# Attention with routed experts: stack loads by head group, row maxima 24 steps ahead

## The diff under test

The maxima of a step are those 24 steps ahead instead of 32, so a body takes the last eight of its own batch and the first 24 of the next. The three score buffers rotate by a running step number and no longer start anew in each body. SyncE issues the stack loads one head group (two loads) at a time: group 0 after the parts are stored, groups 1, 2 and 3 in the next body after its steps 4, 13 and 20 have their scores. The transposes of the maxima move from steps 1 and 23 to steps 9 and 25, with VectorE's negation, GpSimd's splits and the row transfers; the transposes of x and the q projection move from steps 5 and 9 to 1 and 5, and the choice of experts moves later by about four steps.

```diff
+LAG = 24
...
+            def maximum_at(b, s):
+                m = b.c * STEPS + s + LAG
+                return m if 0 <= m < B * STEPS else None
+
+            def exp_bank(b, s):
+                return score_ps[2 * (b.c * STEPS + s) % 3]
+
+            def max_bank(b, s):
+                return score_ps[s % 2] if b.c < 0 else score_ps[(2 * (b.c * STEPS + s) + 1) % 3]
...
@@ TensorE, misc: the work of one step on misc_ps (waits gathered in emptied)
-                            if s == 1 and cur:
-                                wait(pe, S["red_done"], b.count(STEPS, STEPS))
...
-                                max_transpose(1)
...
+                            if s == 9 and cur:
+                                pe.wait_ge(S["red_done"], b.count(STEPS, STEPS))
+                                emptied(s)
+                                max_transpose(1)
...
-                            if s == 23 and nxt:
...
+                            if s == 25 and nxt:
                                 pe.wait_ge(S["red_done"], n1.count(STEPS, STEPS // 2))
...
@@ TensorE, scores and maxima
-                            if s == 0:
-                                wait(pe, S["red_done"], b.count(STEPS, STEPS))
-                            elif s == 1:
-                                wait(pe, S["exp_done"], b.count(STEPS, 0))
-                            elif nxt:
-                                wait(pe, S["red_done"], n1.count(STEPS, s - 1))
-                            elif s == 2:
-                                wait(pe, S["red_done"], b.count(STEPS, STEPS - 1))
-                            else:
-                                wait(pe, S["exp_done"], b.count(STEPS, s - 2))
+                            at_step = b.c * STEPS + s
+                            if at_step == 0:
+                                pe.wait_ge(S["red_done"], LAG)
+                            elif at_step > 1 and at_step - 2 + LAG < B * STEPS:
+                                pe.wait_ge(S["red_done"], at_step - 1 + LAG)
+                            elif at_step > 1:
+                                pe.wait_ge(S["exp_done"], at_step - 2)
...
-                                last = nc.tensor.matmul(score_ps[2 * s % 3][:, a, :], k_stack[b.parity][at, c, kb * P:(kb + 1) * P],
+                                last = nc.tensor.matmul(exp_bank(b, s)[:, a, :], k_stack[b.parity][at, c, kb * P:(kb + 1) * P],
...
-                            c, g = divmod(s, QT)
-                            if s % GROUP == 0:
-                                pe.wait_ge(stack_loaded[s // GROUP], n1.count(LOADS, LOADS))
-                            if not cur:
-                                wait(pe, S["red_done"], n1.count(STEPS, s - 1))
-                            elif s == 0:
-                                wait(pe, S["red_done"], b.count(STEPS, STEPS if not prev else STEPS - 1))
+                            n, m = Batch(0, maximum_at(b, s) // STEPS), maximum_at(b, s) % STEPS
+                            c, g = divmod(m, QT)
+                            if m % GROUP == 0:
+                                pe.wait_ge(stack_loaded[m // GROUP], n.count(LOADS, LOADS))
+                            at_step = b.c * STEPS + s
+                            if at_step < 0:
+                                wait(pe, S["red_done"], at_step + LAG - 1)
+                            elif at_step == 0:
+                                pe.wait_ge(S["red_done"], LAG)
                             else:
-                                wait(pe, S["exp_done"], b.count(STEPS, s))
+                                pe.wait_ge(S["exp_done"], at_step)
                             for a in range(2):
                                 at = slice(a * ROWS, (a + 1) * ROWS)
-                                last = nc.tensor.matmul(score_ps[(2 * s + 1) % 3 if cur else s % 2][:, a, :], q_stack[n1.parity][at, c, g * P:(g + 1) * P],
-                                                        k_stack[n1.parity][at, c, :], start=True, stop=True, tile_position=(a * ROWS, 0))
+                                last = nc.tensor.matmul(max_bank(b, s)[:, a, :], q_stack[n.parity][at, c, g * P:(g + 1) * P],
+                                                        k_stack[n.parity][at, c, :], start=True, stop=True, tile_position=(a * ROWS, 0))
...
-                            if nxt:
+                            if maximum_at(b, s) is not None:
                                 maxima(s)
...
@@ VectorE
-                            if s == 2 and cur:
+                            if s == 10 and cur:
                                 neg(b, 1)
-                            if s <= 8 and prev2:
-                                for k in (2 * s + 4, 2 * s + 5):
+                            if s == 0 and prev2:
+                                choose(p2, 0)
+                                choose(p2, 1)
+                            if 3 <= s <= 12 and prev2:
+                                if s == 3:
+                                    dve.wait_ge(S["exps_sb"], p2.count(1, 1))
+                                for k in (2 * s - 4, 2 * s - 3):
                                     if k <= 20:
                                         choose(p2, k)
...
-                            if s == 24 and nxt:
+                            if s == 26 and nxt:
                                 neg(n1, 0)
-                            if s == 28 and prev:
-                                choose(p1, 0)
-                                choose(p1, 1)
                             if s == 30 and cur:
                                 y_normalise(b, 2)
-                            if s == 31 and prev:
-                                dve.wait_ge(S["exps_sb"], p1.count(1, 1))
-                                choose(p1, 2)
-                                choose(p1, 3)
...
-                            if nxt:
-                                dve.wait_ge(S["sm_done"], n1.count(STEPS, s + 1))
-                                if s % (STEPS // 2) == 0:
-                                    wait(dve, S["maxt_done"], b.count(2, s // (STEPS // 2) + 1))
-                                nc.vector.tensor_reduce(row_max[:, s // (STEPS // 2), :, s % (STEPS // 2)],
-                                                        score_ps[(2 * s + 1) % 3 if cur else s % 2][:, :, :], AX.X, ALU.max).then_inc(S["red_done"], 1)
+                            if maximum_at(b, s) is not None:
+                                n, m = Batch(0, maximum_at(b, s) // STEPS), maximum_at(b, s) % STEPS
+                                dve.wait_ge(S["sm_done"], n.count(STEPS, m + 1))
+                                if m % (STEPS // 2) == 0:
+                                    wait(dve, S["maxt_done"], (n + -1).count(2, m // (STEPS // 2) + 1))
+                                nc.vector.tensor_reduce(row_max[:, m // (STEPS // 2), :, m % (STEPS // 2)],
+                                                        max_bank(b, s)[:, :, :], AX.X, ALU.max).then_inc(S["red_done"], 1)
...
@@ GpSimd
-                        if cur:
-                            split_max(b, 1)
...
                         if proj and not is_first(b):
                             split_q(nc.gpsimd, pool, n2)
+                        if cur:
+                            split_max(b, 1)
...
-                        if nxt:
-                            split_max(n1, 0)
-                        if prev2:
-                            for w in range(2):
-                                for t in range(QT):
+                        for w in range(2):
+                            for t in range(QT):
+                                if prev2:
                                     nc.gpsimd.indirect_dma_start(
                                         routed_d, bass.IndirectOffsetOnAxis(ap=slot_i[p2.parity][:, w, t:t + 1], axis=0),
                                         rows[p2.parity][w][:, t, :], None).then_inc(scattered[p2.parity], 16)
+                                if w == 0 and t == 2 and nxt:
+                                    split_max(n1, 0)
...
@@ SyncE
-                        if nxt:
-                            wait(sp, S["sm_done"], b.count(STEPS, STEPS))
-                            stacks(n1, HG - 1)
                         if cur:
                             wait(sp, S["xbo_ready"], p1.count(1, 0))
                             sp.dma_start(x_res[b.parity][:, :, :], tokens(x_rows, b)).then_inc(xres_loaded[b.parity], 16)
-                            max_rows(b, 1)
+                        if nxt:
+                            wait(sp, S["st_done"], b.count(STEPS, GROUP // 2) if cur else 0)
+                            stacks(n1, 1)
+                        if nxt and not cur:
+                            stacks(n1, 2)
+                            stacks(n1, 3)
                         if proj:
-
-
                             sp.wait_ge(S["split_done"], n2.count(2, 1))
```

(107 more changed lines are left out.)

## What the kernel has to compute

```python
B, T, D, H, hd, rank, E, HID = 16, 512, 128, 16, 8, 8, 8, 512

def attention(x):
    q, k, v = ((x @ W.T + b).reshape(B, T, H, hd).transpose(0, 2, 1, 3) for W, b in ...)
    zq, zk, zv = q @ V, k @ V, v @ V
    att = softmax(einsum('bhqr,bhkr->bhqk', zq, zk) / sqrt(rank))
    y = einsum('bhqk,bhkr->bhqr', att, zv) @ U.T
    return y.transpose(0, 2, 1, 3).reshape(B, T, D) @ Wo.T + bo

def experts(x):                      # two of eight experts for every token
    probs = softmax(x @ gate_w.T)
    scores, idx = top_k(probs, 2);  scores /= scores.sum(-1)
    h = relu(einsum('td,ehd->teh', x, w1) + b1)
    return sum over the two chosen e of scores * (h[e] @ w2[e].T + b2[e])

x = layernorm(x + attention(x))
x = layernorm(x + experts(x))
```

## Baseline

| what | value |
|---|---|
| time, median of 3 runs | 1325.03 us (1323.18 to 1327.8) |
| profiled execution, its own time and its span | 1322.48 us, 1320.3 us |
| busy: TensorE, VectorE, ScalarE, GpSimd | 1076.7, 1015.0, 895.0, 582.3 us |
| mean granted TensorE clock | 0.928 |
| VectorE, 512 reductions of row maxima | 614.3 us busy, 1217 ns each, 138.4 us idle before them |
| ScalarE, 512 exponentials | 519.9 us busy, 1024 ns each, 233.0 us idle before them |
| TensorE, scores and maxima | 207.5 and 209.4 us busy, 54.0 and 105.2 us idle before them |
| window 344 to 345 us | granted clock 0.50, DMA share 0.99, no work on TensorE, VectorE, ScalarE |
| window 414 to 430 us | granted clock 1.00, DMA share 0.01, VectorE 15.34 of 16 us |

### Its profile

How to read it: one execution, slowest core, us unless ns; L and a number is a source line. 1 busy time by engine, 2 the same in 40 slices (tenths; PEclk the granted TensorE clock), 3 DMA queues, 4 the chain that set the end, 5 groups by cost and what they waited for, 6 DMA issues and landing times. The chain is left out here.

```text
span 1320.3 us, 24700 instructions
## 1 busy us (share of the span) xinstructions
PE 1076.7 (82%) x7709; PEld 511.2 (39%) x7709; DVE 1015.0 (77%) x2339; ACT 895.0 (68%) x1113; POOL 582.3 (44%) x780
## 2 busy tenths in 40 slices
PE   3478998879797797979789797977753999999977
PEld 1132222222132221213222222212223999999962
DVE  2588898879797796969789797887235888888855
ACT  1057787668586675858567676766833999999937
POOL 1123415344343533434353343522324777777745
PEclk9999999889798988989899898989966999999989
DMA  2832232341313324131332413220002222222236
GB/s 71 260 114 68 86 106 76 92 119 48 105 51 96 114 57 121 48 100 51 96 103 68 121 49 98 61 78 26 16 11 66 72 68 71 68 70 69 67 132 272
DMA packets 108789, 114.30 MB, mean 87 GB/s; under 512 B 19816, under 2 KB 82066, under 8 KB 108704
## 3 DMA queue, kind: packets, MB, share of 16 engines
q1 hardware_dynamic: 99104, 92.10, 24.9%
q0 software_dynamic: 8448, 16.93, 3.7%
q10 hardware_dynamic: 1152, 4.19, 0.8%
HBM read 64.45 MB, written 48.44 MB: 86 GB/s over the span
## 5 line engine op out<-in xcount | busy, mean ns | idle before, releaser
L853 DVE TENSOR_REDUCE row_max<-score_ps 128x2 f32<-128x1024 f32 x512 | 614.3, 1217 | 138.4 <-PE score_ps L594 83.3
L687 ACT ACTIVATE probs<-score_ps 128x1024 f32<-128x1024 f32 x512 | 519.9, 1024 | 233.0 <-PE score_ps L578 144.9
L556 PE MATMUL av_ps<-probs,v_one 128*9 128x512 f32 x2048 | 290.2, 641 | 11.5 <-ACT probs L687 8.5
L594 PE MATMUL score_ps<-k_stack,q_stack 64*128 64x512 bf16 x1024 | 209.4, 407 | 105.2 <-issue 52.0
L578 PE MATMUL score_ps<-q_stack,k_stack 64*128 64x512 bf16 x1024 | 207.5, 403 | 54.0 <-DVE row_max L853 48.3
L578 PEld LDWEIGHTS score_ps<-q_stack,k_stack 64*128 64x128 bf16 x1024 | 49.0, 93 | 360.3 <-DVE row_max L853 204.2
L1140 ACT ACTIVATE w_cur<-experts 128x1156 f32 x136 | 158.4, 1167 | 42.2 <-PEq L414 22.4
L1236 POOL DMA_INDIRECT y_d<-y_out,place x136 | 136.8, 1006 | 43.6 <-issue 43.6
L388 POOL TENSOR_TENSOR max_parts<-neg_max,zeros 32x128 bf16<-32x128 f32 x32 | 14.2, 445 | 299.5 <-DVE neg_max L700 299.5
L923 POOL DMA_INDIRECT routed_d<-rows,slot_i x128 | 124.8, 975 | 47.8 <-issue 39.4
L1097 PE MATMUL up_ps<-xt_sb,w_cur 128*128 128x128 f32 x1088 | 145.3, 277 | 0.0
(11 more groups left out here) (191 smaller groups left out, 1180.6 us busy)
## 6 DMA issues: line engine op xcount, KB each, us to landing
k_stack<-k_stack_d SPq DMA_DIRECT2D x64, 256.0 KB, 3.3
q_stack<-q_stack_d SPq DMA_DIRECT2D x64, 256.0 KB, 4.1
x_rows_sb<-routed_d SPq DMA_DIRECT2D x136, 65.0 KB
q_stack_d<-q_parts SPq DMA_DIRECT2D x32, 192.0 KB, 2.8
k_stack_d<-k_parts SPq DMA_DIRECT2D x32, 192.0 KB, 2.8
x_in<-L_attn_x SPq DMA_DIRECT2D x16, 256.0 KB
q_stack_d<-q_parts SPq DMA_DIRECT2D x32, 128.0 KB, 2.5
k_stack_d<-k_parts SPq DMA_DIRECT2D x32, 128.0 KB, 2.6
```

Of the source, the lines that this page charges most:

```text
L556: last = nc.tensor.matmul(av_ps[32 * g:32 * g + V_COLS, :], v_one[n.parity][:, kb, HG * hg + g, :], probs[:, (2 * j + g // 2) % P_RING, g ...
L594: last = nc.tensor.matmul(score_ps[(2 * s + 1) % 3 if cur else s % 2][:, a, :], q_stack[n1.parity][at, c, g * P:(g + 1) * P], k_stack[n1.p ...
L687: nc.scalar.activation(probs[:, s % P_RING, :, :], score_ps[2 * s % 3][:, :, :], ACT.Exp).then_inc(S["exp_done"], 1)
L853: nc.vector.tensor_reduce(row_max[:, s // (STEPS // 2), :, s % (STEPS // 2)], score_ps[(2 * s + 1) % 3 if cur else s % 2][:, :, :], AX.X, ...
```

## Measured

The kernel now needs 2.4% less time.

The changed kernel takes 1289.88 us (1286.24 to 1294.48), the kernel before in the same runs 1320.61 us: a ratio of 0.976, 95% interval 0.974 to 0.978. The profiled execution spans 1284.2 us, before 1320.3. All of it lies in the attention part: the expert part's first matmul starts at 975.5 instead of 1011.6 us, and from there to the end it is 308.7 us in both. From the first exponential of body 2 to that of body 14, twelve full bodies, it is 659.3 us instead of 684.6: 54.9 instead of 57.0 us a body. The forecast was 1242 us.

A forecast was written before the change was run, and what follows sets the result against it. The prediction took VectorE and TensorE to share the attention body's pace, with 8.2 us lost at each seam. Sum: 1325 - 115 + 25 + some 5 for uneven seams, about 1240 us; predicted 1242 us, range 1212 to 1285.

The forecast's parts named there:

- the stop coincides with the transfers of the six loads, so I put it down to them: At the seam between bodies: six stack loads stop ScalarE 4.95 us and TensorE 4.45 us; 8.2 us a body with slow matmuls.
- the removed term: At the attention part's seams: spreading the loads and rotating score buffers saves 8.2 us at about 14 seams, 115 us at most.
- The given-back term: Inside each attention body: later transposes of maxima and queued row stores add 1 to 2 us of waiting, about 25 us.
- The strongest way to the other side: Late row maxima miss steps 16 and 0, slow matmuls return, twice 5 us per body: about 1350 us; chance of slower 0.07.

## Afterwards

### Why the prediction was right in direction and wrong in size

**The main cause.** The kernel became faster (ratio 0.976) because GpSimd's eight indirect stores of routed rows are no longer issued in one row at the seam, where one body ends and the next begins: the change slipped the split of the row maxima between the third and the fourth, and the first three now come ahead of it. With that reordering alone in the kernel before, the time was 1280.99 us against 1312.02, a ratio of 0.976 too; with it alone undone in the changed kernel, 1319.45 us, a ratio of 1.004. At the four seams that were read, ScalarE stops 3.0 to 4.4 us after an unbroken row of five or eight stores has begun. Without any stores there is no stop, and a body of the kernel before takes 49.3 us instead of 57.0 (traces of different runs compare to some 0.5 us a body).

**The step that failed: "the stop coincides with the transfers of the six loads, so I put it down to them".** The prediction let the change remove the whole stop by spreading the six stack loads over the body. The stop of 4 to 5 us at the seam was real and was rightly priced at about 8 us a body with the slow matmuls behind it: with the stores left out, about 7.8 us went. But two things coincided with it, the loads and the stores. Six loads in a row without the stores stopped nothing (49.3 us a body, granted clock 1.00). With the loads alone spread, the kernel before took 1321.88 us instead of 1312.76, a ratio of 1.007. The trace of before could have told: its first two bodies have the same loads but nothing to route, and take 48.5 and 48.2 us.

**So the removed term was mis-sized.** The prediction took out 8.2 us at some 14 seams, 115 us. The stores cost 7.8 us a body before and still 4.1 us after, so 3.7 us went: 44 us over twelve bodies, and about 51 at 14 seams. Less 1.6 us a body that the change costs elsewhere, 22 us in all, that leaves 29; the two medians differ by 30.7. Five stores in a row are still enough for a stop.

**The given-back term had about the right size, by another mechanism.** The prediction feared 1 to 2 us a body of waiting for row maxima that come later. No such wait appears: without the stores, ScalarE waits 0.50 us ahead of the exponential of step 0 and not at all ahead of that of step 16, where late maxima would show, and the granted clock is 1.00. But a body of the changed kernel without stores takes 50.8 us, 1.6 more than the kernel before without them, with VectorE 1.8 us a body busier. The change moved the q projection to steps 5 and 6 and the choice of experts to steps 3 to 12, so that two of VectorE's small two-input operations now start beside GpSimd's split of q and end with it, at 1.19 and 1.11 us instead of 0.19. The Trainium skill's "GPSIMD Engine Reference", section "Specifications", says that GpSimd's access to SBUF is shared with VectorE and contends with VectorE instructions that have two SBUF inputs; the trace agrees (both operations have two). That this is what costs the 1.6 us is argued and not shown: 1.2 us are lost in step 13, where GpSimd is idle and VectorE has its residual and statistics in one row, and steps from 16 on win 0.9 us back. Moving the choice away made the operations short again and cured step 13 too, but the ratio of 0.973 (0.970 to 0.976) is not clear of that of the changed kernel.

**The rest of the change about cancels.** The lag of 24 steps, the running buffers, the moved loads and the moved side work together, without the reordered stores, took 57.1 us a body against 57.0 before, and 1319.45 us against 1312.02 (ratio 1.004): the stores cost less with them (6.3 us a body instead of about 7.8), and the 1.6 us inside the body eat that up.

**The strongest way to the other side** was that late row maxima stop the matmuls twice a body, for about 1350 us. It did not happen, as the waits of 0.50 and 0 us show.

**What stays open.** How a row of indirect stores makes the stop. In the kernel before, ScalarE's exponential waits 4.95 us "remote" for scores whose matmul is recorded as done 4.5 us before it starts. The trace's semaphore records narrow this down: the update that this matmul makes is recorded only at 345.58 us, and in the attention part updates more than 2 us behind the recorded end of their instruction are TensorE's alone, at the seams with stores, and none in the two kernels without. So ScalarE and VectorE wait for TensorE's signals, and TensorE's next matmul of maxima waits for the late exponential (it starts at 346.69 us, 0.06 after that ends). Ends of matmuls are modelled, so whether the matmul or only its signal is late cannot be told, and no event in the trace names the holder. The Trainium skill's "DMA: Bandwidth & Descriptors", section "SWDGE vs HWDGE vs iDMA", says that a DMA issued from GpSimd has its descriptors computed in software and written to rings in SBUF, which DMAs from SyncE and ScalarE never use; whether these rings take part in the stop, no run here shows.

The stores are needed for the stop, but the trace of before says that a row alone is not enough for all of it. Its last body has eight stores in a row from 947.93 us with no transfer of SyncE beside them: ScalarE never waits more than 1.79 us there, and TensorE's 2.96 us without a matmul begin only 8.2 us after the row has begun. One body earlier, with the six small transfers of row maxima and a load of x but no stack load beside the row, an exponential waits 5.62 us from 4.0 us after the row has begun. In all six traces with stores it is the same: every row that starts together with those six transfers brings an exponential's wait of over 1 us, 2.9 to 5.2 us after it begins, and a row without them, of three stores or the eight of the last body, brings none within 9 us. So those transfers may be the stores' partner in the stop, and part of the gain may come from the first three stores missing them; no run tested it. Moving the stores to another queue or one by one through the body was not tried either.

### What to carry to other kernels

When two things coincide with a stop, look in the same trace for a stretch that has only one of them (a pipeline's first bodies have the loads but not yet the last stage's stores) before pricing either. Suspect rows of indirect stores from GpSimd, with the transfers issued beside them, and try to break them up: here eight in a row cost about 7.8 us a body, and three and five cost 5.0. When side work is moved, check which engine runs at the new place: two-input VectorE operations beside GpSimd's elementwise work took six times as long.

### What the runs showed of the hardware that was not expected

GpSimd's indirect stores take 0.96 us each at a pitch of 1.26 us. Beside three in a row no exponential waits more than 0.64 us, in any body of the changed kernel or of the kernel before with only its stores reordered, though two stack loads run beside them in most bodies of the changed kernel. Behind five or eight in a row ScalarE's exponentials stand still, from 2.9 to 4.1 us after the row has begun: in the bodies from 2 to 13 for 3.4 to 7.3 us behind eight in the kernel before, and for 1.4 to 4.5 us behind five in the changed kernel. Such a row starts together with the six transfers of row maxima; a row of eight without them, in the last body of the kernel before, brings no wait of ScalarE over 1.79 us. In the kernel before, one row begins at 336.88 us, ScalarE ends its last exponential before the stop at 340.66 and starts the next at 345.61, and the last store is issued at 345.79. TensorE, with no matmul recorded from 342.24 to 346.69 us, then has a lower granted clock: 0.50 (1.2 GHz) from 344 to 354 us, and 1.00 (2.4 GHz) again from 358 to 398 us, ahead of the next stop.
